# Gate and up products of expert steps 8 and 9 from rounded parts instead of FP32

## The edit

Steps 8 and 9 join the steps whose gate and up products are made from rounded parts. The plan thereby gets `w_split` for step 8 inside step 7 and for step 9 inside step 8, each behind the first gate and up.

```diff
-SPLIT_STEPS = range(10, 14)
+SPLIT_STEPS = range(8, 14)
```

## What the kernel has to compute

```python
def _expert_ffn(x, w1, wg, w2):
    return jax.nn.silu(x @ w1) * (x @ wg) @ w2
output = _expert_ffn(x, Ws1, Wsg, Ws2)
...
for e in range(NUM_ROUTED):
    w_e = jnp.sum(topk_probas * (topk_idxs == e), axis=-1)
    output = output + _expert_ffn(x, W1[e], Wg[e], W2[e]) * w_e[..., None]
```

## Baseline

| | before |
|---|---|
| time, median of 3 | 452.88 us |
| the profiled execution's own time | 453.52 us |
| its span in the profile | 451.8 us |
| TensorE busy | 403.7 us (89%) |
| VectorE busy | 337.1 us (75%) |
| ScalarE busy | 156.3 us (35%) |
| GpSimd busy | 137.6 us (30%) |
| VectorE busy, 206.1 to 211.3 / 211.3 to 216.7 / 216.7 to 221.9 us | 4.96 / 4.69 / 4.81 us |
| VectorE busy, 235 to 242 / 242 to 250 us | 6.79 / 7.71 us |
| TensorE busy, 206.1 to 221.9 us | 15.8 us, at the full clock |
| TensorE busy, 235 to 242 / 242 to 250 us | 3.70 / 5.59 us |
| ScalarE's rounded copy of a step's weights (L1178) | 1.05 us |

### Profiler output for the unedited kernel

One profiled execution on the slowest core, in us unless ns is written; L12 is line 12 of the kernel. 1 busy time (PEld: TensorE's weight loads), 2 busy tenths in 40 slices (PEclk: granted clock), 3 DMA queues, 4 the chain that ended last, 5 costly groups with the idle time before them and its releaser, 6 DMA issues. The chain is left out here.

```text
span 451.8 us, 6890 instructions
## 1 busy us (share of the span) xinstructions
PE 403.7 (89%) x2416; PEld 249.3 (55%) x2416; DVE 337.1 (75%) x841; ACT 156.3 (35%) x235; POOL 137.6 (30%) x160
## 2 busy tenths in 40 slices
PE   7899878899998997999995999999979789877875
PEld 3466545744566553565564667775634266543343
DVE  4478638668865999959899765646895965699895
ACT  3446533513332111241253323322116354340331
POOL 4008950008833433353562542000012130011230
PEclk9899999679999999999999899999999869989797
DMA  8820010003220223222598846244001860000001
GB/s 276 243 78 1 4 31 1 2 0 118 71 93 1 93 94 94 89 97 87 139 231 151 141 117 93 73 63 54 1 0 36 128 95 2 2 1 12 13 23 48
DMA packets 33714, 32.69 MB, mean 72 GB/s; under 512 B 3876, under 2 KB 32784, under 8 KB 33680
## 3 DMA queue, kind: packets, MB, share of 16 engines
q1 hardware_dynamic: 31088, 28.99, 28.2%
q0 software_dynamic: 992, 1.68, 1.2%
q10 hardware_dynamic: 1600, 1.57, 1.1%
HBM read 28.04 MB, written 4.19 MB: 71 GB/s over the span
## 5 line engine op out<-in xcount | busy, mean ns | idle before, releaser
L928 PE MATMUL bank<-xnT,wexp 128*128 128x512 f32 x192 | 89.7, 606 | 0.0
L928 PEld LDWEIGHTS bank<-xnT,wexp 128*128 128x128 f32 x192 | 35.8, 193 | 35.7 <-issue 32.4
L609 POOL TENSOR_TENSOR mx_grid<-parts,bl 128x1024 bf16<-128x1024 fp8e4 x9 | 17.2, 1911 | 125.7 <-DVE parts L1745 125.7
L954 PE MATMUL bank<-wexp,wT 128*128 128x256 f32 x192 | 50.3, 384 | 3.2 <-DVE x L1546 3.0
L1217 ACT ACTIVATE silu_sb<-bank 128x512 f32<-128x512 f32 x32 | 19.1, 597 | 82.5 <-PE bank L928 82.5
L1413 DVE TENSOR_SCALAR probs<-probs,hi 128x512 f32<-128x512 f32 x64 | 35.4, 605 | 11.8 <-ACT probs L1167 11.7
L1167 ACT ACTIVATE probs<-bank 128x1024 f32<-128x1024 f32 x32 | 32.3, 1026 | 31.1 <-PE bank L840 31.0
L954 PEld LDWEIGHTS bank<-wexp,wT 128*128 128x128 f32 x192 | 34.9, 190 | 13.6 <-issue 10.2
L840 PE MATMUL bank<-qrep,krep 32*128 32x256 f32 x256 | 35.6, 409 | 2.1 <-ACT probs L1167 1.1
L594 POOL TENSOR_TENSOR mxraw<-mxraw,mx_grid 128x512 f32<-128x512 f32 x12 | 15.3, 1275 | 66.1 <-DVE mx_grid L1580 66.0
L1662 DVE SCALAR_TENSOR_TENSOR probs<-bank,dexp 128x512 f32<-128x512 f32 x24 | 16.5, 687 | 21.9 <-PE bank L1040 21.9
(11 more groups left out here) (276 smaller groups left out, 799.4 us busy)
## 6 DMA issues: line engine op xcount, KB each, us to landing
wexp<-in_L_ffn_W SPq DMA_DIRECT2D x28, 256.0 KB, 4.1
krep<-part_dram SPq DMA_DIRECT2D x32, 128.0 KB, 5.8
qrep<-part_dram SPq DMA_DIRECT2D x32, 128.0 KB, 4.9
wexp<-in_L_ffn_Wg SPq DMA_DIRECT2D x14, 256.0 KB, 4.4
part_dram<-parts POOLq DMA_DIRECT2D x4, 384.0 KB, 3.0
part_dram<-parts SPq DMA_DIRECT2D x4, 384.0 KB, 4.1
x<-in_x ACTq DMA_DIRECT2D x2, 512.0 KB, 7.5
ctx<-in_ctx SPq DMA_DIRECT2D x2, 512.0 KB, 7.2
```

What stands on the lines that cost most here:

```text
L609: gp.tensor_tensor(b3(q_out[:, k % 2, :]), b3(q8[:, k % 2, :]), blocks(bl[:, k % 2, 3, :]), ALU.mult).then_inc(s["q_ready"], 1)
L928: mm = pe.matmul(bank[:, bk, :], lhs, rhs, start=(kk == 0 and q == 0), stop=(kk == KC - 1 and q == len(terms) - 1))
L954: mm = pe.matmul(bank[:, 2 + pair, D * t:D * t + D], hid[k % 2][m][:, col:col + P], wexp[:, k % WR, 2, m, :], start=(m == 0), stop=(m == 1))
```

## On the chip

Run time went up by 1.5%.

The changed kernel takes 458.27 us (median of 4, 454.3 to 459.73) against 452.86 us (median of 4). The ratio on record is 1.0153 with a 95% interval of 1.0087 to 1.0218: slower, while it stays open whether by more than 2%. The profiled execution took 458.41 us, its span is 456.7 us.

A forecast was written before the change was run, and what follows sets the result against it. It took VectorE, nearly full beside an always busy TensorE, as the limit. From 452.9 us it added 2.2 us for a held VectorE operation and took off 0.5 us for filled gaps: 454.6 us, range 451.6 to 456.0.

The forecast's parts named there:

- shorter products on TensorE are worth little: Steps 8 and 9: TensorE loses 2.6 us of work, but with VectorE nearly full the end moves by only about 0.7 us.
- the forecast had kept about 0.5 us: Up to the layer norm: VectorE's filled idle gaps, 0.7 us at most, are partly kept, entering the sum as -0.5 us.
- each of the four blocks of gate and up products to get 0.64 us shorter: Steps 8 and 9, TensorE: eight FP32 products of 3.60 us become twelve rounded ones of 2.96 us, in four blocks.
- the subtraction for step 9 starts right behind GpSimd's rounding operation L600: Starting about 209.6 us, it makes VectorE's L1520 wait until about 212.0 us: +2.2 us.
- this is the only new hold: VectorE, steps 8 and 9: the sum holds one +2.2 us term, for L1520 beside the subtraction for step 9.
- only tensor_scalar operations to be held: VectorE: small tensor_scalar operations meeting a GpSimd operation end when it ends; L1516 took 0.47 us, L1311 1.55 us.
- the subtraction for step 10 meets the layer norm's first tensor_scalar (L1341) instead of its second (L1311): Behind the GpSimd rounding, it meets L1341 instead of L1311, which is about even.
- idle stretches of TensorE can cost clock: TensorE gets idle stretches of 1 to 2.5 us, which can cost clock; no time was given for that.

## Review

### Why the prediction had one of the two holds and missed the other

The change made the kernel slower because GpSimd's two new subtractions of 2.35 us, for steps 8 and 9, each hold one small operation of VectorE until they end, in a part where VectorE had work nearly all the time (14.46 of 15.8 us between 206.1 and 221.9 us in the kernel before). The two operations rose from 0.19 us to 2.35 and 2.32 us. The stretch that holds them, from the routing's logits read in step 7 to the first transpose behind step 9, rose from 29.9 us (two traces) to 33.6 and 33.9 us. With the two subtractions alone left out it was 29.63 us, and the kernel's time 0.9988 of that before; with the subtractions kept and the products in FP32 it was 32.72 us and the time 1.0108. That is shown. It explains 3.7 to 4.0 us of 5.4 (458.27 against 452.86), or of 6.4 us in a second set of executions (means of 459.74 and 453.37 us).

Point by point:

- That shorter products on TensorE are worth little, because VectorE is full beside them: right. Without the subtractions for steps 8 and 9 the stretch shrank by 0.26 us, where the forecast had kept about 0.5 us. The forecast also took each of the four blocks of gate and up products to get 0.64 us shorter, from a block of 2.96 us that had followed an idle stretch; step 9's blocks, behind other products, took 3.12 and 3.09 us instead of 3.60, so some 0.5 us less.
- That the subtraction for step 9 starts right behind GpSimd's rounding operation L600 and holds VectorE's routing for some 2.2 us: right. It started at L600's end and held an operation of the routing for 2.13 us more than its own 0.19. With step 9 alone changed that was the one that was named, the tensor_scalar L1520, for 2.38 us in all; with both steps changed it was its neighbour L1519, a tensor_tensor that starts 0.1 us earlier.
- That this is the only new hold: wrong, and this is the step that failed. The sum, 452.9 + 2.2 - 0.5 us, had one term of 2.2 us; it needed two. The forecast took only tensor_scalar operations to be held, as its rows showed, and so did not look at what the subtraction for step 8 meets. That one started at 202.16 us, and 0.04 us behind it came L1490, a tensor_tensor of the routing with both inputs in SBUF, which took 2.16 us more than its 0.19. Operations with an input in PSUM were not held (0.68 and 0.69 us beside a subtraction in the changed kernel), nor was a reduction beside L600 (L1512, 0.18 us). The section "Who interferes with whom" of the Trainium skill's page "SBUF — State Buffer" says the same: a VectorE instruction in a 2-port mode, which a tensor_scalar can enter, or one with two SBUF inputs beside a GpSimd instruction that reads SBUF, blocks until the other is over. The trace agrees, with 2.35 us for 28 elements a partition; by that rule the timeline of the kernel before shows an operation at risk at both places.
- That the subtraction for step 10 meets the layer norm's first tensor_scalar (L1341) instead of its second (L1311) and comes out about even: half right. In the second trace of the changed kernel it met L1341, and the two together took 2.14 + 0.16 = 2.30 us against 0.17 + 1.55 = 1.72 before, so 0.6 us more. In the first trace it still met L1311, and they took 1.41 us, 0.3 us less.
- That idle stretches of TensorE can cost clock: named, but given no time. TensorE did wait 2.59 us in step 8, and the products behind it ran at the lower clock for some 3.5 us, behind which VectorE waited 0.52 us. In the second trace it waited 2.56 us and kept the full clock. The stretch came out no longer for it in the first, since the subtraction for step 10 then held VectorE for less. Over whole executions the changed kernel's mean clock was 0.951 (4) and 0.949 (6), that of the kernel before 0.958 (58 executions), worth about 2 to 3 us. Whether the change brings this on stays open: with the subtractions left out, and with step 9 alone, the mean clock was 0.952 and 0.951 too, but with the subtractions cut in four, which has the same products, 0.958, and with the products in FP32, 0.956. The parts outside of steps 7 to 9 differed in both directions between the two traces of one and the same kernel, also of the kernel before.
- The range, 451.6 to 456.0 us, was too narrow also for how far single executions of one kernel differ: the kernel before alone ran from 446.6 to 458.4 us over 58 of them, where the times that the forecast had seen lay within 0.5 us.

A sum corrected after the fact, with the 0.3 us that the stretch gained without the subtractions: 452.9 + 2.16 + 2.13 - 0.3 = 456.9 us. The median measured is 1.4 us above it; the runs do not separate what of that is the clock and what is chance.

### What to carry to other kernels

Work moved to GpSimd to relieve TensorE is not free for VectorE: lay each new GpSimd instruction on the timeline and ask which VectorE operation starts beside it, and whether that one has both inputs in SBUF or is a tensor_scalar from SBUF. Here each one met lasted until the GpSimd instruction was over, however small it was. Count every new GpSimd instruction, not just the first that collides, and put it beside operations that read PSUM, or reductions. Shifting the two engines against each other can cost too, if a VectorE operation then meets the start of a GpSimd instruction where another had met its end: 0.6 us here, in the layer norm. Cutting the instruction into pieces helps only where few operations in a row can be held: in one place four out of five each met a piece and lost 1.9 us of the 2.16, in the other one did and lost 0.49 of the 2.13.

### What the runs showed of the hardware

- A GpSimd subtraction that started 0.04 us ahead of a VectorE operation on 28 elements a partition held it to its end, 2.34 us later. The hold shows as a longer duration of the VectorE operation (2.35 us for 0.19), not as idle time ahead of it. At the joint of two GpSimd instructions, 213.41 to 213.45 us, one VectorE operation ended (L1516, 0.47 us) and the next was held again.
- The same idle of 3.3 us of TensorE ahead of step 10's second half was followed by the full clock in one trace of the kernel before (the stretch behind it 7.39 us) and by 0.84 in its other (8.7 us), and by 0.71 and 0.81 in the two of the changed kernel (10.01 and 8.9 us). One trace of each kernel would have put 2.6 us down to the change here.
- Executions of one and the same kernel spread by 11.8 us in 58, in line with the mean granted clock: 3.0 us for each 0.01.
